# A sparse feed-forward kernel: casts of expert weights split by columns, moved, and added for the second block

**Profile.** One profiled execution on the slowest core, in us unless ns is written; L12 is line 12 of the kernel. 1 busy time (PEld: TensorE's weight loads), 2 busy tenths in 40 slices (PEclk: granted clock), 3 DMA queues, 4 the chain that ended last, 5 costly groups with the idle time before them and its releaser, 6 DMA issues.

```text
span 2311.4 us, 29819 instructions; the slowest of 8 cores (2279.1 to 2311.4 us)
## 1 busy us (share of the span) xinstructions
PE 1711.8 (74%) x9563; PEld 850.5 (37%) x9739; DVE 869.3 (38%) x1497; ACT 564.9 (24%) x910; POOL 600.2 (26%) x666
## 2 busy tenths in 40 slices
PE   2888868787788898932575688988888888889500
PEld 2443434343344444411322344444444444444200
DVE  5566212122122222228557676222222222222267
ACT  5200112122122222227634300022222222222100
POOL 0100134334334444310100100044444443444100
PEclk9999989889899999975686799999999999999855
DMA  8999899999999999759896797489999999998398
GB/s 228 140 134 143 167 175 186 196 199 193 199 190 216 227 223 235 221 153 329 208 123 116 106 132 170 91 188 231 212 226 230 235 215 223 232 227 244 104 328 335
DMA packets 119205, 458.29 MB, mean 198 GB/s; under 512 B 44545, under 2 KB 44673, under 8 KB 97554
## 3 DMA queue, kind: packets, MB, share of 16 engines
q0 software_dynamic: 82704, 303.28, 71.0%
q1 hardware_dynamic: 34178, 144.71, 18.2%
q10 hardware_dynamic: 2176, 8.39, 1.2%
HBM read 1389.49 MB, written 158.33 MB: 670 GB/s over the span
## 4 chain that ended last, share of the span: by engine, by line
PE 44%; DMA 38%; DVE 10%; issue 5%; ACT 2%; ACTq 1%; DVEq 0%; POOLq 0%; SPq 0%
DMA wT<-wall,idxwi 17%; PE pa L398 10%; PE pa L409 9%; PE pb L378 8%; DMA xfm<-wall,idxwi 8%; DMA wT<-pout_d 7%; PE pb L323 5%; DMA x_sb<-wall,idxwi 3%; DVE x_sb L929 3%; PE pb L348 2%; PE pa L305 2%; PE pa L293 2%; DMA xln_d<-xln 2%; PE pb L357 1%; DVE wT L786 1%
## 5 line engine op out<-in xcount | busy, mean ns | idle before, releaser
L898 DVE COPY hfm<-pb 128x512 bf16<-128x512 bf16 x192 | 81.6, 425 | 810.6 <-PE pb L357 782.9
L398 PE MATMUL pa<-wT,xgT 128*128 128x512 bf16 x912 | 243.0, 415 | 111.3 <-DMA wT<-wall,idxwi 106.9
L1064 ACT ACTIVATE sG<-pa 128x512 bf16<-128x512 f32 x192 | 114.7, 597 | 524.0 <-PE pa L398 518.7
L913 DVE TENSOR_TENSOR sG<-pa,sG 128x512 bf16<-128x512 f32 x192 | 132.9, 692 | 223.5 <-PE pa L409 214.2
L378 PE MATMUL pb<-wT,hfm 128*128 128x512 bf16 x872 | 213.3, 379 | 2.1
L409 PE MATMUL pa<-wT,xgT 128*128 128x512 bf16 x872 | 211.2, 385 | 2.1
L929 DVE SCALAR_TENSOR_TENSOR x_sb<-wT,w4a,x_sb 128x1024 f32<-128x1024 f32 x128 | 164.4, 1284 | 92.7 <-DMA wT<-pout_d 82.5
L398 PEld LDWEIGHTS pa<-wT,xgT 128*128 128x128 bf16 x912 | 92.1, 103 | 241.1 <-issue 152.7
L1054 ACT COPY spool<-pb 128x512 f32<-128x512 f32 x156 | 91.4, 586 | 232.7 <-PE pb L378 200.8
L1054 ACT COPY xfm<-pb 128x512 f32<-128x512 f32 x152 | 89.1, 586 | 233.6 <-PE pb L378 196.3
L890 DVE COPY xgT<-pb 128x1024 bf16<-128x1024 bf16 x192 | 132.8, 692 | 26.1 <-PE pb L348 21.6
(11 more groups left out here) (227 smaller groups left out, 2341.0 us busy)
## 6 DMA issues: line engine op xcount, KB each, us to landing
wT<-wall POOLq DMA_DIRECT2D x38, 2048.0 KB
wT<-pout_d SPq DMA_DIRECT2D x22, 2048.0 KB, 15.6
wcache<-wall POOLq DMA_DIRECT2D x32, 1024.0 KB, 82.6
xfm<-wall POOLq DMA_DIRECT2D x14, 2048.0 KB
wT<-wcache SPq DMA_DIRECT2D x26, 1024.0 KB
x_sb<-wall POOLq DMA_DIRECT2D x12, 2048.0 KB
wT<-pout_d SPq DMA_DIRECT2D x20, 1024.0 KB, 13.9
wT<-wall POOLq DMA_DIRECT2D x12, 1024.0 KB, 25.1
```

Source lines behind the costliest of these rows:

```text
L398: i_ = te.matmul(pGU[k % 2][:, 0:512], xT[:, 128 * kk:128 * (kk + 1)], wL[b][:, 512 * kk:512 * (kk + 1)], start=(kk == 0), stop=(kk == KC ...
L913: v.tensor_mul(out=hb[q], in0=pGU[2 + q][:, 0:512], in1=sG[:, 512 * q:512 * (q + 1)]).then_inc(S["sp_mul"], 1)
L1064: s.activation(out=sG[:, 512 * q:512 * (q + 1)], in_=pGU[q][:, 0:512], func=AF.Silu).then_inc(S["sp_act"], 1)
```

**Old kernel.**

- median of 3 runs: 2306.65 us (2305.96 to 2311.74)
- the profiled execution: 2312.96 us, span of its slowest core 2311.4 us
- spans of the eight cores: 2279.1 to 2311.4 us
- PE, DVE, ACT, POOL busy: 74%, 38%, 24%, 26% of the span
- GpSimd's DMA queue (q0): 303.28 MB
- SyncE's DMA queue (q1), ScalarE's (q10): 144.71 MB, 8.39 MB
- chain that ended last: PE 44%, DMA 38%, DVE 10%, issue 5%

**Computes.**

```python
# T = 2048 tokens per core, H = 1024, 32 experts of inner size I = 512, top 4, shared expert of 1024
def ffn(h):                                   # h: layer-normed tokens
    topk_idx, topk_w = route(h)               # sigmoid scores, 2 of 4 groups, 4 of 32 experts, scale 2.5
    gate = silu(einsum('th,eih->tei', h, gate_w))
    up = einsum('th,eih->tei', h, up_w)
    expert_out = einsum('tei,ehi->teh', gate * up, down_w)
    mixed = (take(expert_out, topk_idx) * topk_w).sum(1)
    shared = (silu(h @ shared_gate_w.T) * (h @ shared_up_w.T)) @ shared_down_w.T
    return mixed + shared
x = x + 0.5 * ffn(layernorm(x))               # first block
x = x + attention(layernorm(x))               # one head of 128, causal
x = x + 0.5 * ffn(layernorm(x))               # second block, the same weights
```

**Change tried.** The cast of an expert's down rows becomes four casts of 1024 columns each. The wait ahead of the last 12 experts of the second set is gone. The gate and up rows of experts 6, 12, 18 and 24 are cast to a new DRAM buffer, `gcache`, in 32 pieces of 1024 columns: pieces 16 to 31 (experts 18 and 24) behind the down casts of the second set, and pieces 0 to 15 (experts 6 and 12) in the second block, after the load of expert 0. In the second block those four experts' gate and up rows are loaded from `gcache`, by the same queue as before.

```diff
+CGU = (6, 12, 18, 24)
...
+    gcache = nc.dram_tensor("gcache", [len(CGU) * 128, 8192], BF16, kind="Internal").ap()
...
@@ -1154,10 +1156,25 @@
 
     def pool_convert(g, lo, hi):
         for e in range(lo, hi):
-            g.dma_start(out=wcache[128 * e:128 * (e + 1), :],
-                        in_=wall[128 * e:128 * (e + 1), 8192:12288]).then_inc(S["w_cv"], 16)
-
-    def pool_sp_gu(g, e):
+            for c in range(4):
+                g.dma_start(out=wcache[128 * e:128 * (e + 1), 1024 * c:1024 * (c + 1)],
+                            in_=wall[128 * e:128 * (e + 1), 8192 + 1024 * c:
+                                     8192 + 1024 * (c + 1)]).then_inc(S["w_cv"], 16)
+
+    def pool_convert_gu(g, c):
+        n, o = c // 8, 1024 * (c % 8)
+        e = CGU[n]
+        g.dma_start(out=gcache[128 * n:128 * (n + 1), o:o + 1024],
+                    in_=wall[128 * e:128 * (e + 1), o:o + 1024]).then_inc(S["w_cg"], 16)
+
+    def pool_sp_gu(g, inv, e):
+        if inv == 1 and e in CGU:
+            n = CGU.index(e)
+            if n == 0:
+                g.wait_ge(S["w_cg"], 128 * len(CGU))
+            g.dma_start(out=wL[e % NL][:, 0:8192],
+                        in_=gcache[128 * n:128 * (n + 1), :]).then_inc(S[f"sp_wg{e % NL}"], 16)
+            return
         g.dma_start(out=wL[e % NL][:, 0:8192],
                     in_=wall[128 * e:128 * (e + 1), 0:8192]).then_inc(S[f"sp_wg{e % NL}"], 16)
 
@@ -1185,17 +1202,20 @@
 
     def pool_sparse(g, inv, bound):
         g.wait_ge(S["xs_a"], 96 * (inv + 1))
-        pool_sp_gu(g, 2)
+        pool_sp_gu(g, inv, 2)
         pool_sp_dn(g, inv, 2)
         g.wait_ge(S["rt_row"], inv + 1)
         for p in range(3):
             g.wait_ge(S[f"ln_st{p}"], 16 * LNS[p] * (inv + 1))
         for k in range(3):
             pool_sp_x(g, inv, k, bound)
-        pool_sp_gu(g, 0)
+        pool_sp_gu(g, inv, 0)
         pool_sp_dn(g, inv, 0)
+        if inv == 1:
+            for c in range(0, 16):
+                pool_convert_gu(g, c)
         g.wait_ge(S["sh_u"], 32 * (inv + 1))
-        pool_sp_gu(g, 1)
+        pool_sp_gu(g, inv, 1)
         pool_sp_dn(g, inv, 1)
         g.wait_ge(S["sh_d"], 32 * (inv + 1))
         for k in range(3, XB + 1):
@@ -1207,7 +1227,7 @@
             e, i = ORDER[m]
             if i == 2 and e + NL < NG:
                 g.wait_ge(S["sp_u"], J + 1)
-                pool_sp_gu(g, e + NL)
+                pool_sp_gu(g, inv, e + NL)
             if m >= 1:
                 e, i = ORDER[m - 1]
                 if i < 2:
@@ -1217,7 +1237,7 @@
                     g.wait_ge(S["sp_d"], 2 * J)
                     pool_sp_dn(g, inv, e + NL)
                 if m <= 2:
-                    pool_sp_gu(g, m + 2)
+                    pool_sp_gu(g, inv, m + 2)
                     pool_sp_dn(g, inv, m + 2)
                 pool_sp_out(g, inv, m - 1, bound)
         pool_sp_out(g, inv, NSCHED - 1, bound)
@@ -1232,9 +1252,9 @@
                 pool_shared_w(g, a, 0, 8192, "gu")
             for a in range(2):
                 pool_shared_w(g, a, 8192, 12288, "dn")
-            pool_convert(g, 0, 8)
-            g.wait_ge(S["ln_x"], 3 * TT - 2)
-            pool_convert(g, 8, EARLY)
+            pool_convert(g, 0, EARLY)
+            for c in range(16, 32):
+                pool_convert_gu(g, c)
 
     def pool_program(g):
         pool_setup(g)
@@ -1279,7 +1299,7 @@
                              "(k p) f -> p k f", p=128)).then_inc(S[f"mg_ld{b}"], 16)
 
     def sp_down_rows(sy, inv):
-        sy.wait_ge(S["w_cv"], 16 * (NR if inv == 1 else NR - EARLY))
+        sy.wait_ge(S["w_cv"], 64 * (NR if inv == 1 else NR - EARLY))
         for e in (2, 0, 1, *range(3, NG)):
             if inv == 0 and e < EARLY:
                 continue
```

More of the change, by code:

```diff
@@ L49 @@
     "rt_mm", "rt_sg", "rt_sel", "rt_rk", "rt_ab", "rt_r", "rt_row",
-    "w_gu0", "w_gu1", "w_dn0", "w_dn1", "w_cv",
+    "w_gu0", "w_gu1", "w_dn0", "w_dn1", "w_cv", "w_cg",
     "sh_g", "sh_u", "sh_act", "sh_mul", "sh_d", "sh_acc",
```

**Estimate beforehand.** The prediction took the second block's sparse stage to be bound by DMA. From 2306.65 us it took 25 us for four loads without a cast and added 2 us for collisions: 2284 us, range 2268 to 2301.

**Outcome.** The kernel needs nearly the same time, 0.42% more.

The changed kernel took 2319.67 us as the median of 14 runs (from 2309.89), the kernel before 2306.67 us (from 2304.06). The ratio, from which executions that were disturbed as a whole (both kernels have some) are left out, is 1.0042, with a 95% interval of 1.0022 to 1.0061, so about 10 us slower. The forecast was 2284 us.

A forecast was written before the change was run, and what follows sets the result against it.

The forecast's parts named there:

- 2 us for both places: Second block: 2 us charged for layer norm stores beside casts and for casts that run into expert 1's load.
- The second block's sparse stage is bound by DMA, and four loads without a cast give 25 us: Second block's sparse stage: DMA share 1.00 over 530 us, PE busy 460; bytes or casts taken out return 25 us.
- the 7.9 us of DMA time estimated for a load: Sparse stage: a 2.1 MB gate and up load takes 14.0 us of DMA with cast, 6.1 from the bf16 copy.
- 25 of an estimated 32 us: Sparse stage: four loads save 32 us of DMA; 25 counted on, with 70 us of PE idle to lose.
- 8.4 MB of casts are 55 to 75 us of DMA, and 76 us are free: Ahead of the sparse stage: extra casts cost 55 to 75 us; layer norm and shared stage's end have 76 free.
- the idle 0.56 of the layer norm's 56 us: Second block's layer norm: 0.56 of its 56 us of DMA counted as free room for the extra casts.
- A store beside 2 KB rows takes some 5 us, less than the 10.5 that three buffers allow: Second block's layer norm: stores beside 2 KB cast rows take some 5 us, under three tiles of 3.5 us each.
- that store of 11.43 us: Layer norm store in the kernel before, read as having run beside a cast in rows of 8 KB.
- Splitting is neutral by itself: Down casts: splitting them, taken alone, was held for neutral.
- The way to the other side: Stores over 11 us, layer norm 25 us longer, sparse stage 10 us later: time 2317 us; chance of slower 0.08.

**Why the prediction was wrong: DMA time that looked idle was not free.**

**Main cause.** The change lets the casts of 12 experts' down rows run beside the second block's layer norm, and it adds 8.4 MB of gate and up casts. The cost appears in two places. The second block's layer norm went from 54.4 to 68.5 us (mean of the eight cores): a store has to land before its buffer can be used again, and beside the casts the stores landed in 11.9 us and not in 2.6 (medians, slowest cores). The added casts filled the DMA engines up to the sparse stage. Those that were still not done held up the first experts' weights, and the start of the sparse stage (from the end of the shared expert to the end of expert 1) went from 79.0 to 86.7 us. The forecast charged 2 us for both places, and they measured 14.1 and 7.7 us. Against these 22 us stands a gain of 21 us in the run through the other experts in the profiled execution, and of 15 us in two other kernels with the same four experts cast ahead. Timed, the change is 0.42% slower.

These are the stores of the changed kernel's second layer norm, what waited for them, and their time to landing:

```profile
L1280 SPq DMA_DIRECT2D xln_d<-xln x11: 319/320/333, 1233.7 to 1299.6; - x11
...
  ACT xln L1020: 17.8, 8
  ACT xg L1020: 5.1, 4
...
DMA to landing us min/median/max: 10.6/11.9/14.4
```

In the kernel before, the same stores landed like this:

```profile
DMA to landing us min/median/max: 2.0/2.6/25.8
```

**How the two places hang together.** The longer layer norm does not need the added casts. With the gate and up casts left out and the wait still missing, it took 68.8 us, although the DMA engines were busy for only 0.36 of the time from 1410 to 1500 us; the start was 79.6 us. With all the casts, the layer norm cannot be mended by itself. With the wait put back and all else of the change kept, the layer norm was 54.0 us again, but the start took 126.3 us and the kernel 2342.89 us. With five buffers instead of three, so that the casts ran beside the layer norm and it did not wait, the start took 111.9 us, and the kernel was 0.87% slower than the one before. Only with 4.2 MB less of casts on top of that was the start back, at 79.4 us, with a layer norm of 54.3 us; that kernel was as fast as the one before (ratio 1.0007). So with the full set what binds is the amount of casts ahead of the sparse stage. The 4.2 MB that were left out are those queued directly ahead of expert 1's load. Whether they would do less harm behind it was not tried.

Point by point:

- *The second block's sparse stage is bound by DMA, and four loads without a cast give 25 us.* Right in kind. The run from expert 6's load to expert 31's fell from 525.8 to 504.5 us. Cut into parts of five experts, each part that holds one of the four loads fell by 4 to 5 us (105.1, 104.9, 104.6, 104.2 us before; 100.3, 99.9, 99.3, 100.3 after). That is less than the 7.9 us of DMA time estimated for a load, and in two kernels with the same loads the whole gain was 15 us. The forecast's own caution, 25 of an estimated 32 us, was not enough.
- *8.4 MB of casts are 55 to 75 us of DMA, and 76 us are free.* This step failed. At the 108 GB/s that the casts reached almost alone in this kernel (mean of the eight cores over 20 us), 8.4 MB are an estimated 78 us, all of the room and more. And the idle 0.56 of the layer norm's 56 us is not to be had, with three buffers, without making it longer. In the changed kernel the DMA share was 1.02 or above from 1234 us to 1508 us, and PE waited 12.0 us for expert 1's rows, whose load took 33.36 us. The forecast charged nearly nothing for this; it was 7.7 us here and 47 us with the wait put back.
- *A store beside 2 KB rows takes some 5 us, less than the 10.5 that three buffers allow.* This step failed, and it is the bigger part: 11.9 us, and with the 1.2 us that ScalarE takes to write the tile, a buffer came round every 13.1 us. From first to last store that makes five rounds, 65.5 us, and 65.8 were measured (1233.75 to 1299.56 us). The forecast went from 11.43 us beside 8 KB rows down to some 5 us for the shorter rows, with no row that shows it. And that store of 11.43 us had run only partly beside casts: it was issued at 1235.65 us, from 1248 to 1250 us the DMA share was down to 0.39, and the stores issued then landed in 2 to 3 us. The last store of the same layer norm, issued as the casts began again, took the 25.8 us shown above, which the forecast did not use. With the down casts in one piece and no wait, stores landed in 29.6 us (median).
- *How much a shorter row helps.* Over the 2.6 us of a store that mostly had no casts beside it (median, second layer norm of the kernel before), 27.0 us were added by 8 KB rows and 9.3 by 2 KB rows, a ratio of 2.9 and not 4. The Trainium skill, on the page "DMA: Bandwidth & Descriptors", section "Queues, rings and completion order", says that an engine takes turns between queues by packets of several descriptors, and finishes one before it switches. By that a store waits at each turn for several rows of a cast and not for one. That stores become slow beside casts, and slower beside longer rows, is in line with it; no run here shows how many rows go by at a turn, and why the ratio is 2.9 stays open.
- *Splitting is neutral by itself.* Right: the kernel before with the split alone had its layer norm at 54.0 us, the start of its sparse stage at 79.4 and the run through the experts behind it at 524.1 us (54.4, 79.0 and 525.8 us without the split); its times of 2304.80 and 2312.31 us are too few to say more. Where the casts run beside the layer norm, the split is worth 72 us of it (68.5 against 140.6 us).
- *The way to the other side: stores of over 11 us, a layer norm 25 us longer, a start 10 us later.* This is what happened, with 14 and 8 us, and the forecast gave a slower kernel a chance of only 0.08. It had the row that shows it, a store of 11.43 us beside a cast, and explained it away by an estimate.

**What to carry to other kernels.**

Work put into a stretch where the DMA engines look half idle is free only if nothing there waits for a small transfer: take the landing time of that transfer beside bulk traffic, and compare it with the number of buffers times the time of a tile. Add up the DMA time of all that must be done before a stage can start, at the rate of that kind of transfer (here casts from DRAM to DRAM), since a wait removed in front of them only moves the queue. A cast ahead costs its own DMA time once and saves part of it once: with one later use, as here, it pays only as far as the engines are otherwise idle.

**What the runs showed of the hardware that was not expected.**

- A store of 256 KB in rows of 2 KB landed in 2.6 us (median) where mostly no casts ran beside it, 11.9 us beside casts with rows of 2 KB, and 29.6 us beside casts with rows of 8 KB.
- A cast from float32 to bf16, DRAM to DRAM, ran at 112 GB/s written with 8 KB rows and at 108 with 2 KB rows (means of eight cores over 20 us). SyncE's transfers, which do not cast, wrote 344 GB/s of the time that they kept the DMA engines busy (144.71 MB in 18.2% of 2311.4 us).
- In the second block, three of the four 2 MB loads of bf16 rows from `gcache` landed in 11.4 to 13.5 us. The float32 loads of the same size, cast on the way, had a median of 22.8 us over the kernel (those into `wT`).

```profile
L1175 POOL DMA_DIRECT2D wT<-gcache x2: 572/572/572, 1830.6 to 1954.5; - x2
L1175 POOL DMA_DIRECT2D x_sb<-gcache x1: 572/572/572, 1709.0 to 1709.0; - x1
...
DMA to landing us min/median/max: 11.4/13.1/13.5
```

```profile
wT<-wall POOLq DMA_DIRECT2D x36, 2048.0 KB, 22.8
```
